# A recommendation network on one core: the transposes of successive groups in one run, layer 0 outputs in two buffers

## The chip, the core and the metric

The kernel runs on 1 core of one Trainium2 chip. The metric is device time in microseconds (us), lower is better. The kernel before took 169.09 us as the median of 3 runs (167.89, 170.09 and 169.09).

## What is computed

A network of the DLRM kind over 512 samples. Each sample has 13 dense values and 26 indices, one per embedding table of 12,500 rows by 128 float32 values. Everything is float32.

```python
x = relu(dense_x @ bot_w0.T + bot_b0)        # 13 -> 512
x = relu(x @ bot_w1.T + bot_b1)              # 512 -> 256
x = relu(x @ bot_w2.T + bot_b2)              # 256 -> 128
ly = vmap(lambda W, idx: W[idx])(emb_W, lS_i)            # 26 gathered rows of 128
T = concatenate([x[:, None, :], transpose(ly)], axis=1)  # [512, 27, 128]
Z = einsum('bid,bjd->bij', T, T)
R = concatenate([x, Z[:, _LI, _LJ]], axis=1)             # 128 + 351 products below the diagonal
z = relu(R @ top_w0.T + top_b0)              # 479 -> 1024, "layer 0"
z = relu(z @ top_w1.T + top_b1)              # 1024 -> 1024, "layer 1"
p = sigmoid(z @ top_w2.T + top_b2)           # 1024 -> 1
```

## The kernel before

There is no scheduler: the order on each engine is the order in which the program is written, and semaphores join the engines. After the bottom network (lines 372 to 390) the 512 samples are worked through in BLOCKS = 16 groups of Q = 32. For group m the stages are these, and each ends with an increment of a semaphore for which the next engine waits:

1. POOL gathers the embedding rows, 6.5 gathers a group on average (lines 212 to 217), without waiting for anybody once the indices are there. Halves h = 0 (4 gathers) and h = 1 (2 gathers in odd groups, 3 in even ones, where the third holds tables 24 and 25 of two groups) have a semaphore each.
2. PE transposes the rows into the PSUM banks em0 and em1: `embeddings(m, h)`, L351. ACT copies em0 to `vecs` (L230), DVE copies em1 (L321, and in even groups L323 and L326 for the shared tables and for x).
3. PE makes the products of each sample into `zb`, L404, and ACT copies them to `zs` (L255).
4. PE transposes `zs` (L424), ACT and DVE copy (L260, L261, L333, L334), PE transposes again (L433), DVE copies to `r` (L338).
5. Layer 0: PE multiplies x by its part of the weights (L414, ahead of L424) and `r` by the rest (L443). ACT applies relu into `h0` (L265).
6. PE transposes `h0` into the bank ht (L454), and ACT copies it to `h0_t` (L236, function `high`).
7. Layer 1: eight steps of 4 matmuls each, `layer1(m, first, end)`, L367. Stationary is a 32 column piece of `h0_t`, moving are 256 columns of `w1`, and the four matmuls of a step lie on the four column quarters of the array. DVE then adds the bias and takes the dot product with the last weights (L310, L312).

Layer 1 of a group depends on nothing of the next group, so its steps are used as filling: the code of group m holds the steps of group m - 1 at six places, wherever PE would else wait for ACT or DVE. The table HELD = (0, 2, 3, 5, 6, 7, 8) says which: steps 0 and 1 ahead of L404, step 2 behind it, 3 and 4 behind L424, 5 behind L433, 6 behind L443, 7 behind L454. `h0_t` is one buffer, so `high(m)` waits for `l1_mm >= m`, that is for step 7 of group m - 1 (line 235), and step 0 of group m waits for `high(m)` (line 361). On ACT `embeddings(m + 1)` stands behind `high(m)`.

In the program a step has 4 matmuls. The trace has two records for each float32 matmul on a column quarter (8 records a step, 64 a group), and one for each transpose of 128x128.

Of the kernel before, what the change touches and what calls it, by code (L numbers as in the profile page):

```python
# [7 lines left out]
ACT = mybir.ActivationFunctionType  # L8
ALU = mybir.AluOpType

P = 128
# [5 lines left out]
Q = 32  # L17
S = P // Q
BLOCKS = B // Q
# [19 lines left out]
HC = H // P  # L39
NJ = H // S  # L40
NI = NJ // P
# [1 line left out]
C0, C1 = BOT0 // P, BOT1 // P  # L43
W1_DMAS = 4
KCS = [(i, j) for i in range(NI) for j in range(S)]
HELD = (0, 2, 3, 5, 6, 7, 8)


def program(nc, idx, bot_first, bot_biases, bot_rest, top_w0x_t, top_w0z_t, top_w1_t, top_rest, emb, out):
    with ExitStack() as ctx:  # L50
        def sb(name, shape, dt=F32):
            return ctx.enter_context(nc.sbuf_tensor(name, shape, dt))
# [33 lines left out]
        feat = sb("feat", [M, S, KZ])  # L86
        r = sb("r", [KZ + 1, FC, S, GB])
        h0 = sb("h0", [P, NJ])
        h0_t = sb("h0_t", [P, NI, S, Q])
        h1 = sb("h1", [P, NJ])  # L90
        junk = sb("junk", [P, NJ])
        dots = sb("dots", [P, BLOCKS])
# [7 lines left out]
        ht = bank("ht")  # L100
        l1 = [bank(f"l1{i}") for i in range(2)]
# [23 lines left out]
        l1_mm = sem("l1_mm")  # L125
# [93 lines left out]
        @block.scalar  # L219
        def _(act):  # L220
            def relu_bias(dst, src, bias):
                nc.scalar.activation(dst, src, ACT.Relu, bias=bias).then_inc(bot_act, 1)  # L222

            def embeddings(m):
                act.wait_ge(em_mm, 2 * m + 1)
                if m == 0:
                    act.wait_ge(cleared, 1)
                if m >= BUFS:
                    act.wait_ge(z_mm, m - BUFS + 1)
                nc.scalar.activation(em_dst(m, 0), em_src(0), ACT.Copy).then_inc(em_act, 1)  # L230

            def high(m):
                act.wait_ge(ht_mm, m + 1)
                if m > 0:
                    act.wait_ge(l1_mm, m)
                nc.scalar.activation(h0_t.rearrange("p i j u -> p (i j u)"), ht[:, 0:NI * P], ACT.Copy)\  # L236
                    .then_inc(ht_act, 1)

            act.wait_ge(bot1_in, 16)
            act.wait_ge(bot_mm, 1)  # L240
            relu_bias(bx0[:, 0, :], zb[:, :], bb0[:, 0:1])
            act.wait_ge(bot_mm, 3)
            relu_bias(bx0[:, 2, :], ht[:, :], bb0[:, 2:3])
            act.wait_ge(bot_mm, C0 + 1)
            relu_bias(bx1[:, 0, :], l1[0][:, :], bb1[:, 0:1])
            embeddings(0)
            act.wait_ge(bot_mm, C0 + C1 + 1)
            relu_bias(x_t[:, :], zb[:, :], bb2[:, 0:1])
            for m in range(BLOCKS):
                if m > 0:  # L250
                    embeddings(m)
                act.wait_ge(z_mm, m + 1)
                if m > 0:
                    act.wait_ge(ra_mm, m)
                nc.scalar.activation(zs[:, 1:NF, :].rearrange("p f g -> p g f"),  # L255
                                     zb[:, 0:GB * TABLES].rearrange("p (g f) -> p g f", f=TABLES), ACT.Copy).then_inc(z_act, 1)
                act.wait_ge(ra_mm, m + 1)
                if m > 0:
                    act.wait_ge(rb_mm, m)
                nc.scalar.activation(feat_of(0), ra_out(0), ACT.Copy)  # L260
                nc.scalar.activation(feat_of(1), ra_out(1), ACT.Copy).then_inc(ra_act, 1)  # L261
                act.wait_ge(l0_mm, m + 1)
                if m > 0:
                    act.wait_ge(ht_mm, m)
                nc.scalar.activation(h0[:, :], l0[:, 0:NJ], ACT.Relu).then_inc(h0_act, 1)  # L265
                high(m)
            act.wait_ge(rest_in, 16)
            act.wait_ge(lt_mm, 1)
            nc.scalar.activation(probs[:, :], zb[0:BLOCKS, 0:Q], ACT.Sigmoid, bias=b2_col[0:BLOCKS, 0:1])\  # L269
                .then_inc(probs_done, 1)  # L270
# [73 lines left out]
        def _(pe):  # L344
# [9 lines left out]
            def layer1(m, first, end):  # L354
                if m < 0:
                    return
                for at in range(first, end):
                    i, j = KCS[at]
                    c = j * NI + i
                    if at == 0:  # L360
                        pe.wait_ge(ht_act, m + 1)
                        if m > 1:
                            pe.wait_ge(l1_read, m - 1)
                    if m == 0:
                        pe.wait_ge(w1_in[c * W1_DMAS // HC], 16)
                    for n in range(S):
                        last = nc.tensor.matmul(l1[m % 2][n * Q:(n + 1) * Q, 0:NJ], h0_t[:, i, j, :],  # L367
                                                w1[:, c, n * NJ:(n + 1) * NJ], start=(at == 0), stop=(at == HC - 1))
                if end == HC:
                    last.then_inc(l1_mm, 1)  # L370
# [14 lines left out]
            for c in range(C1):  # L385
                pe.wait_ge((bot_act, bot_dve)[c], 3)
                last = nc.tensor.matmul(zb[:, :], bw2[:, c, :], bx1[:, c, :], start=(c == 0), stop=(c == C1 - 1))  # L387
                if c == 0:
                    embeddings(0, 0)
            last.then_inc(bot_mm, 1)  # L390

            for m in range(BLOCKS):
                embeddings(m, 1)
                layer1(m - 1, HELD[0], HELD[1])
                pe.wait_ge(em_act, m + 1)
                pe.wait_ge(em_dve, m + 1)
                if m == 0:
                    pe.wait_ge(cleared, 1)
                else:
                    pe.wait_ge(z_act, m)  # L400
                for g in range(GB):
                    for s in range(S):
                        v = vecs[:, m % BUFS * Q + s * GB + g, :]
                        last = nc.tensor.matmul(zb[s * Q:(s + 1) * Q, g * TABLES:(g + 1) * TABLES], v, v[:, 1:NF],  # L404
                                                start=True, stop=True)
                last.then_inc(z_mm, 1)
                layer1(m - 1, HELD[1], HELD[2])

                if m == 0:
                    pe.wait_ge(w0x_in, 16)  # L410
                else:
                    pe.wait_ge(h0_act, m)
                for j in range(S):
                    nc.tensor.matmul(l0[j * Q:(j + 1) * Q, 0:NJ], x_t[:, m * Q:(m + 1) * Q],  # L414
                                     w0x[:, j * NJ:(j + 1) * NJ], start=True, stop=False)

                pe.wait_ge(z_act, m + 1)
                if m > 0:
                    pe.wait_ge(r_dve, m)
                for t in range(max(map(len, RA_GROUPS))):  # L420
                    for a, ks in enumerate(RA_GROUPS):
                        if t < len(ks):
                            k = ks[t]
                            last = nc.tensor.matmul(ra_out(a)[:, :, INSIDE[k]:INSIDE[k] + COUNT[k]],  # L424
                                                    zs[:, FC * k:FC * (k + 1), :], ident_s[:, :, 0:COUNT[k]],
                                                    start=True, stop=True)
                last.then_inc(ra_mm, 1)
                layer1(m - 1, HELD[2], HELD[3])

                pe.wait_ge(ra_act, m + 1)  # L430
                pe.wait_ge(ra_dve, m + 1)
                for s in range(S):
                    last = nc.tensor.transpose(rb[0:KZ, s * M:(s + 1) * M], feat[:, s, :], ident[0:M, 0:M])  # L433
                last.then_inc(rb_mm, 1)
                layer1(m - 1, HELD[3], HELD[4])

                if m == 0:
                    pe.wait_ge(w0z_in, 16)
                pe.wait_ge(r_dve, m + 1)
                for c in range(FC):  # L440
                    k = KZ + 1 if c == 0 else KZ
                    for j in range(S):
                        last = nc.tensor.matmul(l0[j * Q:(j + 1) * Q, 0:NJ], r[0:k, c, :, :],  # L443
                                                w0z[0:k, c, j * NJ:(j + 1) * NJ], start=False, stop=(c == FC - 1))
                last.then_inc(l0_mm, 1)
                layer1(m - 1, HELD[4], HELD[5])
                if m < BLOCKS - 1:
                    embeddings(m + 1, 0)

                pe.wait_ge(h0_act, m + 1)  # L450
                if m > 0:
                    pe.wait_ge(ht_act, m)
                for i in range(NI):
                    last = nc.tensor.transpose(ht[:, i * P:(i + 1) * P], h0[:, i * P:(i + 1) * P], ident[:, :])  # L454
                last.then_inc(ht_mm, 1)
                layer1(m - 1, HELD[5], HELD[6])

            layer1(BLOCKS - 1, 0, HC)
            pe.wait_ge(fold_step, 2)
            pe.wait_ge(dots_done, BLOCKS)  # L460
# [54 lines left out]
```

## Time and profile before

| | us |
|---|---|
| median of 3 runs | 169.09 |
| lowest and highest | 167.89, 170.09 |
| profiled execution, its own time | 167.63 |
| its span, first to last instruction | 165.7 |

The span is 1.9 us shorter than the time of the same execution. Engines are PE (matmul), PEld (weight load of TensorE, overlaps PE), DVE, ACT, POOL and SP. In a timeline, instructions of one line that follow each other are merged: the row has their start, the time from the first one's start to the last one's end, and their count. As matmuls are pipelined, the distance between the starts of two rows says what a piece of work takes, and the length of a row includes the way through the array of its last matmul. Ends of matmuls are modelled.

### The profile page before, as it was taken

What the parts mean: (1) busy time and instruction counts of PE and PEld (TensorE: products, weight loads), DVE (VectorE), ACT (ScalarE), POOL (GpSimd) and SP (SyncE); (2) the same over time, 40 slices, a digit from 0 to 9 for tenths busy, and PEclk for the clock granted to TensorE, in tenths of its full rate; (3) what the DMA queues carried; (4) which work ended last, traced back from release to release, by engine and by line L of the source; (5) the groups of instructions that cost most, each with busy time, mean ns of one, the idle gap of its engine ahead of it and who ended that gap; (6) DMA issues with size and microseconds to landing.
All of it is one profiled execution on the core that took longest, in us unless ns stands there. A gap on an engine that the chain in (4) does not pass through costs nothing.

```text
span 165.7 us, 6803 instructions
## 1 busy us (share of the span) xinstructions
PE 148.9 (90%) x3078; PEld 85.7 (52%) x3078; DVE 39.0 (24%) x140; ACT 43.7 (26%) x103; POOL 101.0 (61%) x118
## 2 busy tenths in 40 slices
PE   0599958999999999999999999999999999999880
PEld 0144435656565656555556656565656565656340
DVE  2300321213030403132223222221204040404210
ACT  0411323232231403132222232323223141414103
POOL 6777777777777777777777777777777720000000
PEclk9999999999999999999999999999999999999996
DMA  4999993221222122212122212222222210000000
GB/s 132 377 402 381 407 369 72 51 63 51 51 58 60 48 55 66 51 48 65 52 52 58 56 48 64 54 51 56 58 51 53 59 38 4 4 0 6 4 0 1
DMA packets 4973, 14.85 MB, mean 90 GB/s; under 512 B 2129, under 2 KB 2129, under 8 KB 4305
## 3 DMA queue, kind: packets, MB, share of 16 engines
q0 software_dynamic: 3328, 6.82, 16.3%
q1 hardware_dynamic: 1616, 7.60, 12.1%
q8 instruction: 24, 0.39, 1.0%
q14 instruction: 5, 0.03, 0.1%
HBM read 14.41 MB, written 0.00 MB: 87 GB/s over the span
## 4 chain that ended last, share of the span: by engine, by line
PE 86%; ACT 7%; issue 2%; DMA 2%; DVE 1%; ACTq 0%; SPq 0%; DVEq 0%
PE l L367 39%; PE l L443 13%; PE zb L404 7%; PE em L351 6%; PE l L381 6%; PE l L414 4%; ACT h_t L236 4%; PE rr L433 3%; PE rr L424 3%; PE ht L454 2%; DMA bot_a<-in_bot_first 2%; PE zb L375 1%; PE zb L387 1%; ACT L269 1%; ACT L222 1%
## 5 line engine op out<-in xcount | busy, mean ns | idle before, releaser
L215 POOL DMA_INDIRECT rows<-in_emb,idx_all x104 | 98.5, 947 | 31.9 <-issue 31.4
L367 PE MATMUL l<-w,h_t 128*32 128x256 f32 x1024 | 76.9, 384 | 2.8 <-ACT h_t L236 2.2
L367 PEld LDWEIGHTS l<-w,h_t 128*32 128x32 f32 x1024 | 29.8, 109 | 18.3 <-ACT h_t L236 6.8
L443 PE MATMUL l<-w0z,r 126*32 126x256 f32 (+1 forms) x384 | 23.7, 379 | 0.4 <-DVE r L338 0.4
L321 DVE COPY vecs<-em 128x256 f32<-128x256 f32 x16 | 6.8, 426 | 58.0 <-PE em L351 58.0
L351 PE MATMUL em<-ident,rows 128*128 128x128 f32 x104 | 18.2, 288 | 0.0
L351 PEld LDWEIGHTS em<-ident,rows 128*128 128x128 f32 x104 | 11.0, 141 | 13.0 <-issue 13.0
L265 ACT ACTIVATE h<-l 128x256 f32<-128x256 f32 x16 | 6.1, 384 | 41.1 <-PE l L443 41.1
L404 PEld LDWEIGHTS zb<-vecs 128*32 128x32 f32 x1024 | 13.5, 109 | 5.3 <-issue 2.6
L443 PEld LDWEIGHTS l<-w0z,r 126*32 126x32 f32 (+1 forms) x384 | 11.1, 109 | 10.0 <-DVE r L338 3.9
L404 PE MATMUL zb<-vecs 128*32 128x26 f32 x1024 | 14.8, 194 | 1.1 <-issue 0.9
L255 ACT ACTIVATE zs<-zb 128x208 f32<-128x208 f32 x16 | 8.9, 553 | 25.9 <-PE zb L404 25.9
L414 PE MATMUL l<-w0x,x_t 128*32 128x256 f32 x128 | 12.6, 379 | 0.0
L333 DVE COPY feat<-rr 24x124 f32<-24x124 f32 x16 | 4.5, 281 | 32.9 <-PE rr L424 32.9
L236 ACT ACTIVATE h_t<-ht 128x256 f32<-128x256 f32 x16 | 6.1, 384 | 22.5 <-PE l L367 22.0
L381 PE MATMUL l<-bx,bot_c 128*128 128x512 f32 x16 | 9.2, 742 | 2.2 <-ACT bx L222 2.2
L230 ACT ACTIVATE vecs<-em 128x512 f32<-128x512 f32 x16 | 10.1, 629 | 4.0 <-PE em L351 4.0
L424 PEld LDWEIGHTS rr<-ident,zs 128*24 128x24 f32 x288 | 6.0, 102 | 5.8 <-ACT zs L255 5.8
L433 PEld LDWEIGHTS rr<-ident,feat 24*126 24x126 f32 x64 | 5.1, 136 | 7.0 <-ACT feat L261 3.8
L310 DVE TENSOR_TENSOR h<-l,rest 128x256 f32<-128x256 f32 x16 | 6.7, 416 | 6.5 <-PE l L367 6.5
L381 PEld LDWEIGHTS l<-bx,bot_c 128*128 128x128 f32 x16 | 3.8, 242 | 8.4 <-issue 8.4
L424 PE MATMUL rr<-ident,zs 128*24 128x32 f32 (+8 forms) x288 | 7.4, 214 | 0.6 <-ACT zs L255 0.5
(50 smaller groups left out, 78.5 us busy)
## 6 DMA issues: line engine op xcount, KB each, us to landing
w<-in_top_w_t SPq DMA_DIRECT2D x4, 1024.0 KB, 15.5
rows<-in_emb,idx_all POOLq DMA_INDIRECT x104, 3.2
w0z<-in_top_w0z_t SPq DMA_DIRECT2D x1, 1536.0 KB, 10.0
bot_c<-in_bot_rest SPq DMA_DIRECT2D x1, 640.0 KB, 5.2
w0x<-in_top_w0x_t SPq DMA_DIRECT2D x1, 512.0 KB, 5.7
bot_a<-in_bot_first SPq DMA_DIRECT2D x1, 320.0 KB, 3.1
rest<-in_top_rest SPq DMA_DIRECT2D x1, 256.5 KB, 20.4
idx_raw<-in_idx SPq DMA_DIRECT2D x1, 52.0 KB, 1.9
```

What stands on the lines that cost most here:

```text
L215: nc.gpsimd.indirect_dma_start(rows[:, c, :], None, emb, bass.IndirectOffsetOnAxis(idx_all[:, c:c + 1], 0))\
L230: nc.scalar.activation(em_dst(m, 0), em_src(0), ACT.Copy).then_inc(em_act, 1)
L236: nc.scalar.activation(h0_t.rearrange("p i j u -> p (i j u)"), ht[:, 0:NI * P], ACT.Copy)\
L255: nc.scalar.activation(zs[:, 1:NF, :].rearrange("p f g -> p g f"), zb[:, 0:GB * TABLES].rearrange("p (g f) -> p g f", f=TABLES), ACT.Copy) ...
L351: last = nc.tensor.transpose(em[h][:, j * P:(j + 1) * P], rows[:, c, :], ident[:, :])
L367: last = nc.tensor.matmul(l1[m % 2][n * Q:(n + 1) * Q, 0:NJ], h0_t[:, i, j, :], w1[:, c, n * NJ:(n + 1) * NJ], start=(at == 0), stop=(at = ...
L381: last = nc.tensor.matmul(b[:, :], bw1[:, c, i * P:(i + 1) * P], bx0[:, c, :], start=(c == 0), stop=(c == C0 - 1))
L404: last = nc.tensor.matmul(zb[s * Q:(s + 1) * Q, g * TABLES:(g + 1) * TABLES], v, v[:, 1:NF], start=True, stop=True)
L414: nc.tensor.matmul(l0[j * Q:(j + 1) * Q, 0:NJ], x_t[:, m * Q:(m + 1) * Q], w0x[:, j * NJ:(j + 1) * NJ], start=True, stop=False)
L424: last = nc.tensor.matmul(ra_out(a)[:, :, INSIDE[k]:INSIDE[k] + COUNT[k]], zs[:, FC * k:FC * (k + 1), :], ident_s[:, :, 0:COUNT[k]], start ...
L433: last = nc.tensor.transpose(rb[0:KZ, s * M:(s + 1) * M], feat[:, s, :], ident[0:M, 0:M])
L443: last = nc.tensor.matmul(l0[j * Q:(j + 1) * Q, 0:NJ], r[0:k, c, :, :], w0z[0:k, c, j * NJ:(j + 1) * NJ], start=False, stop=(c == FC - 1))
```

## The change

PE: both halves of the row transposes of group m + 1 now stand around the transposes of `h0` of group m, in one run: em0, ht, em1. Before, step 7 of layer 1 of group m - 1 stood between ht and em1. The new table (AFTER_Z, AFTER_RA, AFTER_RB, AFTER_L0 = 1, 3, 4, 5) puts one step behind L404, two behind L424, one behind L433, one behind L443, and the last three (5, 6, 7) behind the run, ahead of L404 of the next group; these belong to group m - 2, seen from the group m whose L404 follows.

`h0_t` becomes two buffers, used by turns. `high(m)` now waits for `l1_mm >= m - 1`, the end of layer 1 of group m - 2. On ACT, `embeddings(m + 1)` moves ahead of `high(m)`. DVE, POOL and SP keep their order. No instruction is added or left out on any engine.

```diff
-HELD = (0, 2, 3, 5, 6, 7, 8)
+AFTER_Z, AFTER_RA, AFTER_RB, AFTER_L0 = 1, 3, 4, 5
...
-        h0_t = sb("h0_t", [P, NI, S, Q])
+        h0_t = [sb(f"h0_t{i}", [P, NI, S, Q]) for i in range(2)]
...
                 act.wait_ge(ht_mm, m + 1)
-                if m > 0:
-                    act.wait_ge(l1_mm, m)
-                nc.scalar.activation(h0_t.rearrange("p i j u -> p (i j u)"), ht[:, 0:NI * P], ACT.Copy)\
+                if m > 1:
+                    act.wait_ge(l1_mm, m - 1)
+                nc.scalar.activation(h0_t[m % 2].rearrange("p i j u -> p (i j u)"), ht[:, 0:NI * P], ACT.Copy)\
                     .then_inc(ht_act, 1)
...
             for m in range(BLOCKS):
-                if m > 0:
-                    embeddings(m)
                 act.wait_ge(z_mm, m + 1)
...
                 nc.scalar.activation(h0[:, :], l0[:, 0:NJ], ACT.Relu).then_inc(h0_act, 1)
+                if m < BLOCKS - 1:
+                    embeddings(m + 1)
                 high(m)
...
+            embeddings(0, 1)
             for m in range(BLOCKS):
-                embeddings(m, 1)
-                layer1(m - 1, HELD[0], HELD[1])
+                layer1(m - 2, AFTER_L0, HC)
                 pe.wait_ge(em_act, m + 1)
                 pe.wait_ge(em_dve, m + 1)
...
-                layer1(m - 1, HELD[1], HELD[2])
+                layer1(m - 1, 0, AFTER_Z)
...
-                layer1(m - 1, HELD[2], HELD[3])
+                layer1(m - 1, AFTER_Z, AFTER_RA)
...
-                layer1(m - 1, HELD[3], HELD[4])
+                layer1(m - 1, AFTER_RA, AFTER_RB)
...
-                layer1(m - 1, HELD[4], HELD[5])
+                layer1(m - 1, AFTER_RB, AFTER_L0)
                 if m < BLOCKS - 1:
                     embeddings(m + 1, 0)
...
                 last.then_inc(ht_mm, 1)
-                layer1(m - 1, HELD[5], HELD[6])
-
+                if m < BLOCKS - 1:
+                    embeddings(m + 1, 1)
+
+            layer1(BLOCKS - 2, AFTER_L0, HC)
             layer1(BLOCKS - 1, 0, HC)
```

What this does to the order on PE, from layer 0 of an even group to the products of the odd group behind it (em and ht are the banks of the transposes, h_t is `h0_t`, l a bank of layer 0 or 1, zb the products). Before:

```order
L443 MATMUL l<-w0z,r 32x256 x12
L367 MATMUL l<-w,h_t 32x256 x4
L351 MATMUL em<-ident,rows 128x128 x4
L454 MATMUL ht<-ident,h 128x128 x2
L367 MATMUL l<-w,h_t 32x256 x4
L351 MATMUL em<-ident,rows 128x128 x2
L367 MATMUL l<-w,h_t 32x256 x8
L404 MATMUL zb<-vecs 32x26 x32
```

And in the changed kernel, at the same place:

```order
L443 MATMUL l<-w0z,r 32x256 x12
L367 MATMUL l<-w,h_t 32x256 x4
L351 MATMUL em<-ident,rows 128x128 x4
L454 MATMUL ht<-ident,h 128x128 x2
L351 MATMUL em<-ident,rows 128x128 x2
L367 MATMUL l<-w,h_t 32x256 x12
L404 MATMUL zb<-vecs 32x26 x32
```

The four layer 1 matmuls between the two runs of transposes have joined the eight behind them. The count up to L404 is the same, 16 of L367 in both.

On ACT, between relu of layer 0 and the copy of the products, before:

```order
L265 ACTIVATE h<-l 128x256
L236 ACTIVATE h_t<-ht 128x256
L230 ACTIVATE vecs<-em 128x32x16
L255 ACTIVATE zs<-zb 128x8x26
```

And in the changed kernel, where the same operations have the lines L263, L230, L236 and L253:

```order
L263 ACTIVATE h<-l 128x256
L230 ACTIVATE vecs<-em 128x32x16
L236 ACTIVATE h_t<-ht 128x256
L253 ACTIVATE zs<-zb 128x8x26
```

The copy of the embeddings and the copy of the transposed layer 0 output have changed places.

## Rows read from the trace of the kernel before

**Rows 1.** Page: engines, the span in 40 slices, and the last chain by line.

```profile
PE 148.9 (90%) x3078; PEld 85.7 (52%) x3078; DVE 39.0 (24%) x140; ACT 43.7 (26%) x103; POOL 101.0 (61%) x118
...
PE   0599958999999999999999999999999999999880
...
PEclk9999999999999999999999999999999999999996
...
PE l L367 39%; PE l L443 13%; PE zb L404 7%; PE em L351 6%; PE l L381 6%; PE l L414 4%; ACT h_t L236 4%; PE rr L433 3%; PE rr L424 3%; PE ht L454 2%; DMA bot_a<-in_bot_first 2%; PE zb L375 1%; PE zb L387 1%; ACT L269 1%; ACT L222 1%
```

**Rows 2.** Waits: engine, line, what it waited for: us in total, times, longest.

```profile
ACT h_t L236 <- PE l L367: 22.0, 15, 1.5
...
PEld l L367 <- ACT h_t L236: 6.8, 16, 1.0
...
PE l L367 <- ACT h_t L236: 2.2, 9, 0.6
```

**Rows 3.** Timeline of PE, group 8 to group 9: start, us, what, count.

```profile
87.06 0.66 PE L351 MATMUL em<-ident,rows 128*128 128x128 f32 x4
87.56 0.38 PE L454 MATMUL ht<-ident,h 128*128 128x128 f32 x2
87.87 0.64 PE L367 MATMUL l<-w,h_t 128*32 128x256 f32 x8
88.44 0.55 PE L351 MATMUL em<-ident,rows 128*128 128x128 f32 x3
89.07 1.07 PE L367 MATMUL l<-w,h_t 128*32 128x256 f32 x16
89.96 0.96 PE L404 MATMUL zb<-vecs 128*32 128x26 f32 x62
```

**Rows 4.** Timeline of ACT and DVE over the same stretch.

```profile
86.77 0.38 ACT L265 ACTIVATE h<-l 128x256 f32<-128x256 f32 x1 [2.55 <-PE l L443]
88.64 0.38 ACT L236 ACTIVATE h_t<-ht 128x256 f32<-128x256 f32 x1 [1.48 <-PE l L367]
88.92 0.63 ACT L230 ACTIVATE vecs<-em 128x512 f32<-128x512 f32 x1
91.29 0.56 ACT L255 ACTIVATE zs<-zb 128x208 f32<-128x208 f32 x1 [1.75 <-PE zb L404]
...
89.02 0.42 DVE L321 COPY vecs<-em 128x256 f32<-128x256 f32 x1 [3.90 <-PE em L351]
89.36 0.28 DVE L323 COPY vecs<-em 128x128 f32<-128x128 f32 x1
89.56 0.22 DVE L326 COPY vecs<-x_t 128x64 f32<-128x64 f32 x1
```

**Rows 5.** Timeline, group 7 to group 8 (two row transposes).

```profile
79.13 0.64 PE L367 MATMUL l<-w,h_t 128*32 128x256 f32 x8
...
79.70 0.44 PE L351 MATMUL em<-ident,rows 128*128 128x128 f32 x2
...
80.33 1.07 PE L367 MATMUL l<-w,h_t 128*32 128x256 f32 x16 [0.20 <-ACT h_t L236]
...
81.22 0.95 PE L404 MATMUL zb<-vecs 128*32 128x26 f32 x62
```

**Rows 6.** Timeline, group 0 to group 1, where no layer 1 work stands between.

```profile
27.18 0.44 PE L454 MATMUL ht<-ident,h 128*128 128x128 f32 x2
...
27.45 0.38 PE L351 MATMUL em<-ident,rows 128*128 128x128 f32 x2
...
27.87 0.42 DVE L321 COPY vecs<-em 128x256 f32<-128x256 f32 x1 [2.84 <-PE em L351]
...
28.09 1.07 PE L367 MATMUL l<-w,h_t 128*32 128x256 f32 x16 [0.25 <-ACT h_t L236]
...
28.98 0.98 PE L404 MATMUL zb<-vecs 128*32 128x26 f32 x63
```

**Rows 7.** Timeline, the last group.

```profile
155.73 0.44 PE L454 MATMUL ht<-ident,h 128*128 128x128 f32 x2
...
156.10 0.64 PE L367 MATMUL l<-w,h_t 128*32 128x256 f32 x8
...
157.30 3.66 PE L367 MATMUL l<-w,h_t 128*32 128x256 f32 x64 [0.56 <-ACT h_t L236]
```

**Rows 8.** Timeline, the products of group 15, when the gathers have ended.

```profile
150.26 0.71 PE L404 MATMUL zb<-vecs 128*32 128x26 f32 x62
...
151.04 0.56 ACT L255 ACTIVATE zs<-zb 128x208 f32<-128x208 f32 x1 [1.20 <-PE zb L404]
```

**Rows 9.** The gathers' line: durations min/median/max, first and last start.

```profile
L215 POOL DMA_INDIRECT rows<-in_emb,idx_all x104: 940/944/1107, 4.0 to 133.0; - x104
...
DMA to landing us min/median/max: 2.5/3.2/6.8
```

**Rows 10.** Windows: length, busy us (x) by engine, PEclk, DMA share, GB/s.

```profile
26.40:28.00 1.60, 1.44 (x16) 0.84 (x8) 0.13 (x1) 0.73 (x3) 1.05 (x2) 1.00 0.20 46
```

More of the change, by code:

```diff
@@ L366, in layer1 @@
                     for n in range(S):
-                        last = nc.tensor.matmul(l1[m % 2][n * Q:(n + 1) * Q, 0:NJ], h0_t[:, i, j, :],
+                        last = nc.tensor.matmul(l1[m % 2][n * Q:(n + 1) * Q, 0:NJ], h0_t[m % 2][:, i, j, :],
                                                 w1[:, c, n * NJ:(n + 1) * NJ], start=(at == 0), stop=(at == HC - 1))
```

## The prediction

> **What bounds the kernel now.** I read the page first. PE is busy 90% of the span, its row of slices is full from the eighth to the last but two, and the chain that ended last is PE work for the most part, layer 1 (L367) ahead of all. One entry in that chain is not PE's: ACT's copy into `h0_t` (L236), 4% of the span [rows 1]. So PE sets the pace, and time can only come from work that PE no longer does, or from gaps in its stream. The change removes no instruction, so gaps are what I look for.
>
> Then the waits. L236 waited 22.0 us in 15 waits for PE's L367, while TensorE's weight loads of L367 waited 6.8 us in 16 for L236, and PE itself 2.2 us in 9 [rows 2]. That is a circle: PE finishes step 7 of layer 1, only then may ACT overwrite `h0_t`, and only then can PE start step 0 of the next group.
>
> The timeline of one group's end shows it [rows 3, 4]. PE starts four row transposes at 87.06, the `h0` transposes at 87.56, step 7 of layer 1 (8 records) at 87.87, three row transposes at 88.44, steps 0 and 1 (16 records) at 89.07, and the products at 89.96. ACT's L236 runs from 88.64 to 89.02, though the `h0` transposes had ended at 87.94: it waited for step 7. PE resumes at 89.07, 0.05 us after it.
>
> **What the pieces cost.** Eight more records of L367 lengthen a row from 0.64 to 1.07, so 8 records are 0.43 us of array time. Rows of four and three transposes are 0.66 and 0.55 long [rows 3], rows of two 0.44 [rows 5], so a transpose is 0.11 us. Now the steps between the starts of rows 3:
> - step 7 to the second run of transposes: 88.44 - 87.87 = 0.57, of which 0.43 is work. Going over from quarter-array matmuls to full-array transposes costs 0.14.
> - `h0` transposes to step 7: 87.87 - 87.56 = 0.31, of which 0.22 is work. Going back costs 0.09.
> - three transposes to step 0: 0.63, of which 0.33 is work and 0.09 the way back. 0.21 is the wait for L236. With two transposes the same step is 80.33 - 79.70 = 0.63 too [rows 5], with 0.22 of work: 0.32 of wait. The chain over ACT fixes both at the same length.
>
> **The sum for one group.** From the first transpose of the run to the products it is now 89.96 - 87.06 = 2.90. In the changed kernel: four transposes up to the `h0` transposes 0.50 (unchanged, the relu on ACT ends at 87.15 in either order); `h0` to em1 transposes 27.45 - 27.18 = 0.27, the only such neighbours before [rows 6]; three transposes and the way back 0.33 + 0.09 = 0.42, or 0.31 for two; 24 records of L367 where 16 take 0.89 to the products, so 0.89 + 0.43 = 1.32. Together 2.51 with three transposes, 2.40 with two. The gain is 0.39 or 0.50. The boundary occurs 14 times (into groups 2 to 15), seven of each kind: 7 x 0.39 + 7 x 0.50 = 6.23 us.
>
> The Trainium skill says the same of the cause of 0.14 and 0.09: its page "TensorEngine Tiling (Array Packing)", section Key Properties, states that changing the tiling mode drains TensorE. By that rule alone, two changes fewer per group, the gain would be the 14 x 0.23 of the first rival; the rows have the wait on top.
>
> **What must stay hidden.** *The copies ahead of the products.* DVE's L321 starts 0.58 after the first em1 transpose and L326 ends at 89.78, so 1.34 after it [rows 4]; the new cover is 0.42 + 1.32 = 1.74. Slack 0.4 less a semaphore's 0.07 or so. In odd groups DVE has L321 alone, 0.42. ACT copies em0 from about 0.7 to 1.3 us after the run's start and then does L236, 0.38, to about 1.7; the products start at 2.4 and step 0 of the new group only behind them. I cost these at nothing. Were the cover gone, each 0.1 us past the slack would cost 0.7 us in even groups. *DVE's dot product* of group m - 2 now waits for the 24 records and runs beside the products; 0.9 us of it end about 3.5 us after the run's start, the next copies (L333) come at about 4.7. *Behind L404* one step stands as before, so the waits for L255 keep their cover, and so do the places behind L424, L433 and L443, which keep 16, 8 and 8 records.
>
> **The ends.** Group 1: products at 28.98 now, behind 16 records that waited for L236. In the changed kernel nothing stands between, and the products wait for DVE's copy, 27.87 + 0.42 = 28.29 [rows 6], so about 28.36: 0.62 earlier. The 16 records are not lost, they are done at the end: there 24 records stand at 156.10 instead of 8, take 3 x 0.43 = 1.29, and L236 no longer waits for them, so the last 64 start at 157.39 where they start at 157.30 now [rows 7]: 0.09 later. Net gain 0.53.
>
> **One loss.** While gathers run, the products take longer: from the first record of L404 to ACT's L255 91.29 - 89.96 = 1.33 [rows 3, 4], against 151.04 - 150.26 = 0.78 when they have ended [rows 8]. Why, the trace doesn't say. The last gather starts at 133.0 whatever PE does [rows 9]. The products of group 13 start at 133.80 and are fast; shifted 6 us ahead they fall among the gathers and lose 0.55.
>
> Sum: 6.23 + 0.53 - 0.55 = 6.2 us. The profiled execution took 167.63 (span 165.7), which gives 161.4 (span 159.5). That execution is at the low end: with the three runs the mean of the four is 168.7. From that mean 162.5, and this is my number.
>
> **The rivals.**
> *Only the changes of array form are won* (the wait for L236 is replaced by another of its length: PE arrives earlier and meets late copies, or instructions that are not there yet). For it speaks that the products are slowed by something outside PE already; against it the slack above. 14 x 0.23 + 0.53 = 3.8 with no loss by the shift, 163.9, or 164.9 from the mean: about 2.2%, at the edge. With the shift's loss, or less than that won, it is within 2%.
> *The gathers become the bound.* 104 in 130 us is 1.25 each, 8.1 us a group [rows 9]; a group takes 8.74 now (79.13 to 87.87 in rows 5 and 3), 8.3 after. Still slower than the gathers, so their lead never shrinks. If they bound all the same, the end would be at 133.0 + 3.2 plus what lies behind the last em1 transposes, some 17 us: a span of 153, below the forecast. No bound here.
> *The products stop being slow.* If the longer stretch of large matmuls ahead of them helps, up to 12 x 0.55 = 6.6 us more: 156. Groups with 16 records ahead and group 1 with a stall ahead are slow alike, so I hardly believe it.
> *Slower: the clock falls.* The granted clock is in its top tenth in every slice but the last [rows 1], the level of 2.4 GHz. The run grows from six transposes to eight or nine, and if the clock fell to 1.2 GHz behind it, the 24 records would take 1.29 more in each of 14 groups: 18 us, 179. It decides from 6.2 / 14 = 0.44 us per group on, a third of that stretch. Against it: between groups 0 and 1 eight transposes stand in a row, with 1.00 granted there [rows 10].
> The page "TensorE: Matmul & The Clock Gate" of the Trainium skill, Part 4, states that a transpose doesn't count as busy for the clock, which speaks for this rival; the trace has only the one such place, and there it doesn't agree.
>
> **How the numbers follow.** Forecast 0.76 (own range 160.5 to 164.5: 0.02 us more or less per change of form, half the wait left, the spread of runs). Only the changes of form or less 0.15 (164.5 to 168). Products faster 0.05 (155 to 160). Slower 0.04. The gathers have no time of their own. The range from 159.8 to 165.5 leaves out the two tails and the lower half of the first rival. About 2% is what a measurement of this kernel can tell from none: 165.7 against the median of 169.09. Faster by more 0.85, within 0.11, slower 0.04.
>
> **What would show it.** Right: the wait of L236 for L367 gone, the run em0, ht, em1 about 1.2 us from its first transpose to the first L367 behind it, then 24 records of L367, products 2.4 to 2.5 us after the run's start, period 8.3 while gathers run. Wrong: L404 with a wait for the copies (L321, L326 or L230), that run longer than 1.3 us, a step from L404 to L255's start other than 1.33, or a granted clock below 1.00.

## The result

The changed kernel takes 159.63 us, median of 4 runs (158.42 to 162.96), beside 168.49 for the kernel before. The ratio is 0.948, 95% interval 0.942 to 0.954: 8.9 us less, where I forecast 6.2 and 162.5 us. The ratio leaves out the slow executions, such as the one of 162.96, in which TensorE's clock was lower for a while. A second measurement gave 159.00 beside 167.54, ratio 0.950 (0.947 to 0.954). The direction was right; the time lies just outside the low end of the range, 159.8.

### The profile page after: what moved, and what is told of

It is laid out like the page before. It is cut to its first block, busy times and chain, and to the rows that moved or that the text cites. A ratio compares the mean times of both kernels' runs of the same rounds, so it can differ in the third digit from the quotient of the medians.

```text
span 161.1 us, 6802 instructions
## 1 busy us (share of the span) xinstructions
PE 145.8 (90%) x3078; PEld 90.3 (56%) x3078; DVE 40.7 (25%) x140; ACT 43.5 (27%) x103; POOL 101.3 (63%) x118
## 4 chain that ended last, share of the span: by engine, by line
PE 89%; ACT 4%; DMA 2%; issue 2%; DVE 1%; SPq 0%; ACTq 0%; DVEq 0%
PE l L367 37%; PE l L443 14%; PE em L351 9%; PE zb L404 8%; PE l L381 6%; PE rr L433 4%; PE l L414 3%; PE rr L424 3%; PE ht L454 2%; DMA bot_a<-in_bot_first 2%; ACT zs L253 2%; PE zb L375 1%; PE zb L387 1%; ACT L269 1%; ACT L222 1%
## 5 line engine op out<-in xcount | busy, mean ns | idle before, releaser
L367 PE MATMUL l<-w,h_t 128*32 128x256 f32 x1024 | 72.2, 386 | 0.1
L367 PEld LDWEIGHTS l<-w,h_t 128*32 128x32 f32 x1024 | 31.0, 110 | 13.2 <-issue 2.7
L443 PE MATMUL l<-w0z,r 126*32 126x256 f32 (+1 forms) x384 | 25.0, 394 | 0.4 <-DVE r L338 0.4
L321 DVE COPY vecs<-em 128x256 f32<-128x256 f32 x16 | 6.8, 427 | 50.0 <-PE em L351 50.0
L351 PE MATMUL em<-ident,rows 128*128 128x128 f32 x104 | 18.1, 289 | 0.0
L263 ACT ACTIVATE h<-l 128x256 f32<-128x256 f32 x16 | 6.1, 384 | 42.5 <-PE l L443 42.5
L443 PEld LDWEIGHTS l<-w0z,r 126*32 126x32 f32 (+1 forms) x384 | 11.4, 112 | 10.5 <-DVE r L338 3.9
L253 ACT ACTIVATE zs<-zb 128x208 f32<-128x208 f32 x16 | 8.9, 555 | 29.4 <-PE zb L404 29.4
L351 PEld LDWEIGHTS em<-ident,rows 128*128 128x128 f32 x104 | 12.2, 145 | 7.6 <-issue 7.6
L404 PEld LDWEIGHTS zb<-vecs 128*32 128x32 f32 x1024 | 13.5, 112 | 5.0 <-issue 1.1
L404 PE MATMUL zb<-vecs 128*32 128x26 f32 x1024 | 14.0, 196 | 1.5 <-issue 1.5
L230 ACT ACTIVATE vecs<-em 128x512 f32<-128x512 f32 x16 | 10.2, 635 | 13.2 <-PE em L351 13.2
L381 PE MATMUL l<-bx,bot_c 128*128 128x512 f32 x16 | 9.7, 778 | 2.2 <-ACT bx L222 2.2
L414 PE MATMUL l<-w0x,x_t 128*32 128x256 f32 x128 | 11.1, 395 | 0.0
L424 PEld LDWEIGHTS rr<-ident,zs 128*24 128x24 f32 x288 | 7.0, 106 | 5.8 <-ACT zs L253 5.6
L433 PEld LDWEIGHTS rr<-ident,feat 24*126 24x126 f32 x64 | 5.3, 140 | 7.3 <-ACT feat L259 7.3
L424 PE MATMUL rr<-ident,zs 128*24 128x20 f32 (+8 forms) x288 | 7.7, 219 | 0.8 <-ACT zs L253 0.4
L433 PE MATMUL rr<-ident,feat 24*126 24x24 f32 x64 | 6.8, 222 | 1.1 <-DVE feat L334 0.9
```

The lines of the kernel that those rows point to most:

```text
L351: last = nc.tensor.transpose(em[h][:, j * P:(j + 1) * P], rows[:, c, :], ident[:, :])
L381: last = nc.tensor.matmul(b[:, :], bw1[:, c, i * P:(i + 1) * P], bx0[:, c, :], start=(c == 0), stop=(c == C0 - 1))
```

## The profile after

These rows are of a second profiled execution of the changed kernel, whose span is 156.6 us (165.7 before). In the first one TensorE's clock fell for a while near the start; that is taken up at the end. The page's head and its chain by line, for [rows 1]:

```profile
span 156.6 us, 6802 instructions
...
PE 141.6 (90%) x3078; PEld 87.4 (56%) x3078; DVE 40.7 (26%) x140; ACT 43.5 (28%) x103; POOL 101.3 (65%) x118
...
PE l L367 38%; PE l L443 13%; PE em L351 9%; PE zb L404 7%; PE l L381 5%; PE l L414 4%; PE rr L433 4%; PE rr L424 4%; PE ht L454 2%; DMA bot_a<-in_bot_first 2%; PE zb L375 1%; PE zb L387 1%; ACT L269 1%; ACT L222 1%; ACT zs L253 1%
```

The copy into `h0_t` has left the chain, and so have its waits: of those in [rows 2] none is left in the list of the changed kernel. The timeline of PE, ACT and DVE at the end of group 8 (its counterparts are [rows 3, 4] with three transposes and [rows 5] with two, as here; start, us, what, count):

```profile
89.44 0.62 PE L367 MATMUL l<-w,h_t 128*32 128x256 f32 x8
...
89.98 0.66 PE L351 MATMUL em<-ident,rows 128*128 128x128 f32 x4
90.48 0.38 PE L454 MATMUL ht<-ident,h 128*128 128x128 f32 x2
90.68 0.63 ACT L230 ACTIVATE vecs<-em 128x512 f32<-128x512 f32 x1 [0.61 <-PE em L351]
90.70 0.38 PE L351 MATMUL em<-ident,rows 128*128 128x128 f32 x2
...
91.01 1.50 PE L367 MATMUL l<-w,h_t 128*32 128x256 f32 x24
91.11 0.43 DVE L321 COPY vecs<-em 128x256 f32<-128x256 f32 x1 [3.07 <-PE em L351]
91.20 0.37 ACT L236 ACTIVATE h_t<-ht 128x256 f32<-128x256 f32 x1
92.01 0.94 POOL L215 DMA_INDIRECT rows<-in_emb,idx_all  x1 [0.30 <-issue]
92.33 0.77 PE L404 MATMUL zb<-vecs 128*32 128x26 f32 x64
...
92.99 0.64 PE L367 MATMUL l<-w,h_t 128*32 128x256 f32 x8
...
93.14 0.56 ACT L253 ACTIVATE zs<-zb 128x208 f32<-128x208 f32 x1 [1.56 <-PE zb L404]
93.26 1.02 POOL L215 DMA_INDIRECT rows<-in_emb,idx_all  x1 [0.30 <-issue]
```

From the first transpose to the products it is 92.33 - 89.98 = 2.35 us; the prediction had 2.40 for two transposes. DVE's copy ends at 91.54, ACT's em0 copy at 91.31, both well ahead of the products. That part went as written.

The last two rows are what did not. From L404 to ACT's L253 it is 93.14 - 92.33 = 0.81, with gathers running on POOL. The prediction had 1.33 for every group while they run. One group later it is 1.37:

```profile
99.57 0.94 POOL L215 DMA_INDIRECT rows<-in_emb,idx_all  x1 [0.30 <-issue]
100.24 1.01 PE L404 MATMUL zb<-vecs 128*32 128x26 f32 x64
...
100.82 0.94 POOL L215 DMA_INDIRECT rows<-in_emb,idx_all  x1 [0.30 <-issue]
...
101.61 0.55 ACT L253 ACTIVATE zs<-zb 128x208 f32<-128x208 f32 x1 [2.23 <-PE zb L404]
```

The difference between the two is where they fall in the rhythm of the gathers, which start every 1.25 us. At 92.33 the last gather began 0.32 us earlier, at 100.24 0.67 us earlier, and the second one meets the end of one gather and the start of the next. I read that distance ("phase") and the time from L404 to ACT's copy for every group of this execution, of the kernel before and of the one with two buffers only (below), while gathers ran:

| phase of L404, us | L404 to ACT's copy, us |
|---|---|
| 0.09 to 0.16 | 0.91 to 0.95 |
| 0.24 to 0.36 | 0.78 to 0.81, twice 1.05 and 1.07 |
| 0.39 to 0.56 | 1.02 to 1.06 |
| 0.61 to 0.87 | 1.29 to 1.37 |
| 0.96 to 1.25 | 1.01 to 1.21 |

The added time is not all PE's. Group 3 of the changed kernel, phase 0.46:

```profile
43.38 0.77 PE L404 MATMUL zb<-vecs 128*32 128x26 f32 x64
...
44.17 1.16 POOL L215 DMA_INDIRECT rows<-in_emb,idx_all  x1 [0.30 <-issue]
...
44.44 0.56 ACT L253 ACTIVATE zs<-zb 128x208 f32<-128x208 f32 x1 [1.81 <-PE zb L404]
```

L404's row is as long as in the cheap group at 92.33 (0.77), and yet ACT's copy starts 1.06 after it instead of 0.81. In the dear group at 100.24 the row is longer as well, 1.01. Its single records have one pause of 0.21 us, which begins 1.17 us after the last gather's start, 0.08 ahead of the next one's; in groups 2, 5, 8 and 12 of the kernel before a pause of 0.17 to 0.20 begins at 1.17 to 1.20. So a part of the delay is a pause in PE's stream, and the rest lies between PE's last record and ACT's start. "Products" below means the whole of it, L404 to ACT's copy.

In the kernel before, groups 2 to 12 all have a phase of 0.77 to 0.87, and a dear time, 1.29 to 1.33. One of them:

```profile
80.44 0.94 POOL L215 DMA_INDIRECT rows<-in_emb,idx_all  x1 [0.30 <-issue]
...
81.69 0.94 POOL L215 DMA_INDIRECT rows<-in_emb,idx_all  x1 [0.30 <-issue]
...
82.54 0.55 ACT L255 ACTIVATE zs<-zb 128x208 f32<-128x208 f32 x1 [1.74 <-PE zb L404]
```

Its L404 starts at 81.22 [rows 5]. I don't take it for chance that all groups are alike: from group 3 to 13 the starts of L404 lie 8.76 us apart, which is 7 gather periods (8.75). Undisturbed a group takes 8.23, as groups 13 to 15 show. The products are delayed by about 0.55 at phases of 0.61 to 0.82, by 0.52 at 0.85 and by 0.30 at 1.09: a group that comes later in the period is delayed less, so the phase is drawn to the point where 8.23 plus the delay, 0.52, is seven periods. In the changed kernel L404 starts at 43.38 in group 3 and at 124.69 in group 13: 8.13 a group, 6.5 periods (8.13). The expectation on record for this execution was 13 periods, 16.25, for two groups, against 8.3 for each group if the price were fixed; two took 16.26. The phases go by turns, 0.33 and 0.97 in groups 4 to 8, 0.66 and 0.14 in groups 10 to 14. Spread phases delay a group by about 0.3 on average: 8.13 - 7.84 here and, in kernels below, 8.40 - 8.10 and 8.55 - 8.23. So the changed kernel pays what is usual, and the kernel before paid more, 0.53 in each group. I had taken the 1.33 for a price; it was the state of a beat. That is theory A of the experiments. Theory B is the prediction's: a fixed price for each group while gathers run.

## Experiments: the beat

**Second buffer alone.** The order of the kernel before, with the wait taken out of the circle.

```diff
-        h0_t = sb("h0_t", [P, NI, S, Q])
+        h0_t = [sb(f"h0_t{i}", [P, NI, S, Q]) for i in range(2)]
...
-                if m > 0:
-                    act.wait_ge(l1_mm, m)
+                if m > 1:
+                    act.wait_ge(l1_mm, m - 1)
```

> The kernel before with only the second buffer for the transposed layer 0 output; the order of work stays. Theory A (beat with the gathers): the products of a group (L404 to ACT's copy) take 0.8 to 1.4 us depending on where they fall in the 1.25 us period of the gathers, so that the group's time is drawn to multiples of it. Without the wait for L236 a group needs 7.96 us undisturbed; put through the durations by phase that the two traces show, groups average about 8.3 while gathers run, and the time falls by 4.5 to 5.5 us, to about 163 (ratio 0.97). Theory B (fixed price of 1.33 us per group's products): only the wait goes, 14 x 0.27 less about 0.5, 3.3 us or ratio 0.98. Theory C (the wait is replaced by another): no change.

Measured: 163.03 us, ratio 0.973 (0.971 to 0.974). In its profile:

```profile
86.39 0.55 PE L351 MATMUL em<-ident,rows 128*128 128x128 f32 x3
...
86.87 1.07 PE L367 MATMUL l<-w,h_t 128*32 128x256 f32 x16
```

Three transposes to step 0 take 0.48 instead of 0.63 in [rows 3], and the weight loads of L367 wait 0.8 us for L236 in all, where it was 6.8 [rows 2]. The chain over ACT no longer fixes the length. Groups 3 to 13 take 8.40 on average with phases all over the period. So half of the gain of the change comes from the buffer alone, 4.6 us, more than the 14 x 0.27 = 3.7 that the wait was worth: theory A's number, not B's. One premise of both numbers was wrong. The wait for L236 is in part replaced by another: in every even group DVE's L326 now ends 0.10 us ahead of L404 (0.18 in the kernel before), and the groups behind the gathers take 7.97 (14 to 15) and 8.48 (13 to 14, of which 0.25 is a delay by a gather), 8.10 on average and not the 7.96 of the expectation. Apart from the gathers the buffer is then worth 14 x 0.13 = 1.8 us, and 2.8 of the 4.6 are the beat's. That theory A's total came out so well is partly luck.

**New order with one buffer.**

```diff
-        h0_t = [sb(f"h0_t{i}", [P, NI, S, Q]) for i in range(2)]
+        h0_t = sb("h0_t", [P, NI, S, Q])
...
-                if m > 1:
-                    act.wait_ge(l1_mm, m - 1)
+                if m > 0:
+                    act.wait_ge(l1_mm, m)
```

> The changed kernel with one buffer again: high(m) waits for the end of layer 1 of group m - 1, but in the new order that ends ahead of the products and step 0 of group m stands behind them. If the new order alone removes the wait, the time is that of the changed kernel (ratio 0.94 to 0.955). If the second buffer is needed, step 0 waits and 0.2 to 0.3 us a group come back: ratio 0.965 to 0.975.

Measured: 160.41 us, ratio 0.956 (0.954 to 0.959), against 0.948 and 0.950 of the changed kernel. The order alone takes the copy out of PE's way nearly as well:

```profile
85.69 0.83 PE L404 MATMUL zb<-vecs 128*32 128x26 f32 x64
...
86.00 0.39 ACT L236 ACTIVATE h_t<-ht 128x256 f32<-128x256 f32 x1 [1.43 <-PE l L367]
86.44 0.64 PE L367 MATMUL l<-w,h_t 128*32 128x256 f32 x8
86.57 0.56 ACT L253 ACTIVATE zs<-zb 128x208 f32<-128x208 f32 x1 [0.18 <-PE zb L404]
```

L236 waits for the three late steps and then runs beside the products; it ends at 86.39, 0.05 us before step 0 starts. The products' time is never below 0.88 here while gathers run. Once the order is new, the second buffer is worth less than one per cent (0.6 to 0.8).

**Useless work ahead of the products.** Four matmuls, 0.43 us of array time, in both kernels:

```diff
+                if m > 0:
+                    for j in range(S):
+                        nc.tensor.matmul(l0[j * Q:(j + 1) * Q, 0:NJ], x_t[:, m * Q:(m + 1) * Q],
+                                         w0x[:, j * NJ:(j + 1) * NJ], start=True, stop=True)
                 pe.wait_ge(em_act, m + 1)
```

> The kernel before with four useless matmuls (8 records, 0.43 us of array time) ahead of the products of each group from group 1 on, written into the layer 0 bank that is started anew afterwards. Theory A (beat with the gathers): a group needs 8.66 us undisturbed and still takes 7 gather periods, 8.74, while gathers run; only group 1 and those after the last gather pay: 1.3 to 2 us in all, ratio 1.01. Theory B (fixed price for the products): 15 x 0.43 = 6.4 us, ratio 1.038.

> The changed kernel with the same four useless matmuls ahead of the products. Theory A: 7.78 + 0.43 = 8.21 us undisturbed, which is drawn to 7 gather periods, 8.74, as the kernel before was: 12 x 0.62 + 3 x 0.43 = 8.7 us more than the changed kernel, about the time of the kernel before (ratio 0.99 to 1.0). Theory B: 6.4 us more than the changed kernel, ratio 0.985.

On the kernel before: 170.53 us, ratio 1.018 (1.014 to 1.022), 2.9 us for 6.4 us of work. Groups 3 to 12 take 8.86 instead of 8.76, at phases of 0.11 to 0.20 instead of 0.8: of 0.43 us more work a group 0.10 shows while gathers run. That is seven gathers for each group still, but their period has grown; it is now the gathers that give way:

```profile
89.86 0.95 POOL L215 DMA_INDIRECT rows<-in_emb,idx_all  x1 [0.30 <-issue]
91.11 1.15 POOL L215 DMA_INDIRECT rows<-in_emb,idx_all  x1 [0.30 <-issue]
...
92.57 0.95 POOL L215 DMA_INDIRECT rows<-in_emb,idx_all  x1 [0.30 <-issue]
```

The gather at 91.11, beside the products from 91.30, lasts 1.15 instead of 0.95, and the next comes at 92.57, 1.46 later. Theory A had forecast 1.3 to 2 us in all, since it let the gathers keep their 1.25; 2.9 is above that, and far below the 6.4 of theory B, which is out. On the changed kernel: 164.31 us, ratio 0.980 (0.977 to 0.983), some 5 us more, 8.53 a group. Theory A's number (8.7 us more, a fall into the seven period state) was wrong and B's 6.4 nearer. The phases wander there (0.20, 0.95, 0.85, 0.54 and round again), so this work costs nearly its own length. Behind the last gather a group takes 8.16 there (138.85 to 147.01). That lacks 0.59 to 8.75, a little more than the largest delay seen, 0.56; the kernel before with this work takes 8.66 and lacks 0.09. It fits a beat that holds a kernel only where the delays can fill the distance to a whole number of periods.

**Without the gathers.** Both kernels gather for four groups only and then transpose those rows again. The outputs are not the reference's.

```diff
-            for m in range(BLOCKS):
+            for m in range(4):
                 for h in range(2):
...
-                cols = cols_of(m, h)
-                pe.wait_ge(row_in[2 * m + h], 16 * len(cols))
+                cols = cols_of(m % 4, h)
+                pe.wait_ge(row_in[2 * (m % 4) + h], 16 * len(cols))
```

> The kernel before with gathers for the first four groups only; later groups transpose the rows of those again, so the output is not the reference's. The gathers end at about 37 us. If they are what slows the products, groups 2 to 12 take 8.23 us instead of 8.75: 11 x 0.53 = 5.8 us less, about 162 (ratio 0.965). If not, the time stays (ratio 1.0).

> The changed kernel, likewise with gathers for the first four groups only; the output is not the reference's. Theory A: 7.8 us a group from group 2 on, 13 x 0.3 = 4 us less than the changed kernel, about 156 (ratio 0.93); and the distance to the kernel before without gathers is then the plain sum of the prediction, 6.23 + 0.53 less one group, about 6.2. Theory B (the distance of the two kernels has another cause than the products): the distance stays at 7.5 to 9 us.

Measured: 161.60 us (ratio 0.964, 0.961 to 0.968) and 155.37 us (0.931, 0.925 to 0.936). From group 3 on the products of the first take 0.78 or 0.79 in each group and a group takes 8.23; those of the second take 0.81, and a group 7.84:

```profile
95.17 0.71 PE L404 MATMUL zb<-vecs 128*32 128x26 f32 x62
...
95.95 0.56 ACT L255 ACTIVATE zs<-zb 128x208 f32<-128x208 f32 x1 [1.20 <-PE zb L404]
```

```profile
98.33 0.77 PE L404 MATMUL zb<-vecs 128*32 128x26 f32 x64
99.14 0.56 ACT L253 ACTIVATE zs<-zb 128x208 f32<-128x208 f32 x1 [1.68 <-PE zb L404]
```

(The first pair is of the kernel before without gathers, the second of the changed one.) The two are 6.2 us apart. With gathers they are 8.5 to 8.9 apart. So the missing 2.3 to 2.7 us are the gathers' interference, of which the kernel before suffers more. (That 6.2 is also the total of the prediction is luck: without gathers its loss of 0.55 does not arise, and its sum is 6.23 + 0.53 = 6.8. The clock fell for about 3 us in the profiled execution of the kernel before without gathers, but little of the distance is due to it: the other three executions have a median of 161.27, 5.9 above the changed kernel's.)

**A slower gather, first attempt.** A memset of one element on POOL behind every second gather.

```diff
                             .then_inc(row_in[2 * m + h], 16)
+                        if c % 2:
+                            nc.gpsimd.memset(scr[0:1, c:c + 1], 0.0)
```

> The kernel before with a tiny memset on POOL behind every second gather, which makes the gathers' mean period longer by perhaps 0.05 to 0.1 us (from 1.25 to about 1.33). Theory A (beat): 7 such periods would be 9.2 us, too far above the 8.23 us that a group needs undisturbed (8.23 + 0.57 at most), so the kernel can't stay where every group's products meet a gather's end; it falls to a mixture with 0.1 to 0.3 us less a group: although the gathers are slower, the time falls by 1.5 to 3 us (ratio 0.985). Theory B (the gathers slow the products by a fixed amount): time unchanged or, with the gathers ending some us later, 0.5 us longer (ratio 1.0 to 1.005).

The premise failed: the memset went into the pause between two gathers and their period stayed 1.25 us.

```profile
79.33 0.94 POOL L216 DMA_INDIRECT rows<-in_emb,idx_all  x1 [0.31 <-issue]
80.27 0.09 POOL L220 MEMSET scr<- 1x1 f32 x1
80.58 0.95 POOL L216 DMA_INDIRECT rows<-in_emb,idx_all  x1 [0.21 <-issue]
```

167.53 us, ratio 0.999 (0.997 to 1.001). It still shows one thing: this execution began with group 0 at phase 1.10, not 0.78. Group 1 was at 1.13 (1.09 in the kernel before), group 3 at 0.75, and the rest at 0.68 to 0.75, 8.75 a group. The beat draws it there from another start.

**A slower gather, second attempt.** The same with a memset of 128x192, 0.27 us, which is longer than the pause allows.

```diff
                             .then_inc(row_in[2 * m + h], 16)
+                        if c % 2:
+                            gp.wait_ge(scr_done, done)
+                            nc.gpsimd.memset(scr[:, :], 0.0).then_inc(scr_done, 1)
+                            done += 1
```

> The kernel before with a memset of 128x192 on POOL behind every second gather, longer than the pause between two gathers, so that their mean period grows from 1.25 to some 1.30 to 1.37 us. Theory A (beat): seven such periods are over 9.1 us and out of reach for a group that needs 8.23 to 8.8, so the products no longer all meet a gather's end; groups take 8.4 to 8.6 while gathers run. Although the gathers are slower and end some 8 us later, the time falls by 1.5 to 3 us (ratio 0.983 to 0.99). Theory B (a fixed amount for each group while gathers run): one group more is slow, 0.5 us longer (ratio 1.003).

```profile
79.26 0.94 POOL L218 DMA_INDIRECT rows<-in_emb,idx_all  x1 [0.30 <-issue]
80.21 0.27 POOL L223 MEMSET scr<- 128x192 f32 x1
80.64 0.95 POOL L218 DMA_INDIRECT rows<-in_emb,idx_all  x1 [0.16 <-issue]
```

The 104 gathers now start 1.32 us apart on average, 7 us more in all, and the kernel is faster: 165.60 us, ratio 0.991 (0.988 to 0.995). Groups 3 to 13 take 8.55 instead of 8.76. The gain is 1.5 us, the low end of the forecast and small, but the interval excludes none, and it has the sign that only theory A gives: more work on POOL, less time.

## Experiments: what in a gather disturbs the products

Two variants of the changed kernel, from group 4 on, both with the rows of the first four groups transposed again. The first gathers 32 floats a row instead of 128; the second puts a memset of POOL's in each gather's place.

```diff
-                        nc.gpsimd.indirect_dma_start(rows[:, c, :], None, emb,
+                        n = D if m < 4 else 32
+                        nc.gpsimd.indirect_dma_start(rows[:, c, 0:n], None, emb if m < 4 else emb.rearrange("r (k d) -> (r k) d", k=4),
```

```diff
+                        if m >= 4:
+                            gp.wait_ge(scr_done, done)
+                            nc.gpsimd.memset(scr[:, :], 0.0).then_inc(scr_done, 1)
+                            done += 1
+                            continue
```

> The changed kernel, from group 4 on each gather brings 32 floats a row instead of 128 (the table seen as rows of 32), and the rows of the first four groups are transposed again; the output is not the reference's. A quarter of the bytes, as many gathers and as many descriptors. If the bytes moved disturb the products, they take 0.8 us everywhere from group 5 on and the time is that of the kernel without gathers (155.4). If the making and starting of a gather does, the products still take 0.8 to 1.4 by phase, and the time is that of the changed kernel (159).

> The changed kernel, from group 4 on each gather replaced by a memset of 128x1024 on POOL (no transfer), the rows of the first four groups are transposed again; the output is not the reference's. If POOL's own activity on its memory port disturbed the products, they would be slow still and the time near 159. If it takes a gather's descriptors or transfer, 0.8 us everywhere and 155.4.

The narrow gathers: 159.72 us, ratio 0.953 (0.946 to 0.961), products of 0.81 to 1.37 us by phase as in the changed kernel, 0.97 and 1.37 by turns at the end. A quarter of the bytes changes nothing. The memsets: 155.50 us, ratio 0.928 (0.924 to 0.932), products of 0.78 to 0.81 us in every group from 3 on, as without gathers, though POOL is busy throughout (MEMSET, 955 ns each). So it is neither the amount of data nor what a memset of POOL does, but something that a gather of 128 rows has, wide or narrow, and a memset has not: the making and starting of its transfers, or the transfers themselves, whose number stayed the same. Which of these, and why the products feel it, stays open. No other stage is slower while gathers run, as far as the timelines show: without them a group of the kernel before is 0.53 shorter, and the products with ACT's copy account for 0.54.

## Experiments: one step more behind the products

As ACT's copy comes late in dear phases and L424 waits for it, a step of layer 1 moved behind the products might be free.

```diff
-AFTER_Z, AFTER_RA, AFTER_RB, AFTER_L0 = 1, 3, 4, 5
+AFTER_Z, AFTER_RA, AFTER_RB, AFTER_L0 = 2, 4, 5, 6
```

> The changed kernel with two steps of layer 1 behind the products instead of one, and two instead of three ahead of them (table 2, 4, 5, 6). If PE is itself free while the products are slow and only waits for ACT's late copy, the additional step lies in that wait: 0.2 to 0.4 us less in each slow group, 2 to 3 us in all (ratio 0.93). If PE is busy or held up itself, nothing is won, and the thinner cover ahead of the products costs up to 0.1 us in even groups (ratio 0.95).

It is slower than either expectation: 163.69 us, ratio 0.973 (0.968 to 0.979), 4 to 5 us above the changed kernel. Groups take 7.9 to 8.4 or 8.8 to 9.3, mostly by turns, also when the gathers have ended, and some of the long ones have a gap like this:

```profile
89.46 0.44 PE L424 MATMUL rr<-ident,zs 128*24 128x104 f32 x16
...
90.65 1.07 PE L367 MATMUL l<-w,h_t 128*32 128x256 f32 x15 [0.57 <-issue]
...
91.65 0.42 PE L433 MATMUL rr<-ident,feat 24*126 24x24 f32 x4
```

PE's layer 1 matmuls wait for nothing that the program names ("issue"). I made no run on it, and the cause is open. None of the variants that do the whole work beats the changed kernel.

## Why the prediction was wrong in size

- *The circle over L236* was read rightly. It went with the second buffer alone (6.8 us of waits to 0.8), and with the new order alone nearly so.
- *The sum for one group* held at the place for which it was made: 2.35 for 2.40 and, into even groups, 2.45 for 2.51; the `h0` to em1 step took 0.22 for 0.27. Behind the products 0.10 us a group came back: without gathers L404 to L424 takes 1.48 to 1.61 in groups 3 to 15, where it was 1.40. DVE's dot product now lies beside the products; that this is the reason is not shown. Per group the gain is 0.39 instead of 0.445 without gathers (8.23 to 7.84), 0.8 us less in all.
- *The copies hidden at nothing*: right; L326 ends 0.45 ahead of the products in even groups. The one wait of L404 for a copy is in group 1, 0.56 us, and there for ACT's L230 where I had expected DVE's L321.
- *The ends*: in the last group 88 records of L367 run in one piece from 146.90 for 4.96 us, without the wait of 0.56 of [rows 7]. Group 1 gained more than forecast, 6.72 us from group 0's products to its own instead of 7.79: of these 1.07, 0.5 is group 0's products at a cheap phase, so again the gathers.
- *"One loss"*, the term for the products while gathers run, is the step that failed. It put 1.33 on every group up to 13 in both kernels and added 0.55 for one more: in groups 2 to 14 of the changed kernel 12 x 0.55 = 6.6 us of delay. Measured: 1.08 on average in groups 2 to 13, 0.27 above the 0.81 without gathers, and 0.56 in group 14, which became dear instead (1.37): 12 x 0.27 + 0.56 = 3.8. That is 2.8 us less. Group 0's cheap phase adds 0.5, group 1's dear one (1.33, where it was 1.08) takes 0.2, and the smaller gain per group takes 0.8: 6.2 + 2.8 + 0.5 - 0.2 - 0.8 = 8.5, where 8.5 and 8.9 were measured. (The spans of the two profiled executions are 9.1 apart; 0.5 of that lies ahead of group 0's products.) I had both rows, 1.33 and 0.78, but not the period of 8.76 set against 1.25. Nor is the last gather's start fixed "whatever PE does": it is at 133.0 in the kernel before, 133.3 in the changed one and 134.3 with the useless work in the kernel before.
- *The gathers as a bound*: not as a limit on the rows, as I said. L351 never waits for a gather in the changed kernel, and the last gather starts at 133.3, the last of its transposes at 139.5. But the rival was nearer than I held: by the beat the changed kernel runs at 8.13 a group, the rate of the gathers. I compared 8.1 with 8.3 and dropped it.
- *The products stop being slow*: I gave it 0.05 on the wrong ground, a longer stretch ahead of them. Of its 6.6 us 2.8 came, through the phase.
- *Only the changes of form*: out, and *the clock behind the longer run*: no transposes in a steady group are followed by a fall.

## What to carry to other kernels

If a stage's time in a steady loop stands in a trace as one number, compare the loop's period with the periods of whatever runs beside it. Where it is a whole multiple (or, over two turns, a half one), the number may be a state and not a price: less work may bring more than its length, and more work may cost little. The price is found by taking the other stream away in both kernels and comparing those.

## What the runs showed that I had not expected

The products (64 records in 0.55 us) and the gathers disturb each other: from the first of these records to ACT's copy it is 0.8 to 1.37 us, and a gather takes 0.95 to 1.16 us. A part of the delay falls behind PE's last record. A gather of a quarter of the bytes disturbs as much.

In the first profiled execution of the changed kernel the granted clock fell between groups 0 and 2. Windows of it (length, busy us by engine, PEclk, DMA share, GB/s):

```profile
24.50:35.60 11.10, 9.50 (x150) 6.55 (x150) 1.69 (x6) 2.75 (x8) 8.36 (x10) 0.54 0.28 72
35.60:43.40 7.80, 7.80 (x193) 5.07 (x191) 2.46 (x9) 2.37 (x6) 5.97 (x7) 1.00 0.21 53
```

Between the products of groups 0 and 2 lay 18.63 us instead of 15.03, so that the stretch cost 3.6 us; its time was 162.96. PE stood still for 0.93 us ahead of L433 of group 0, around the fall, and for 0.44 ahead of L443; the second execution has nearly the same pauses, 0.81 and 0.44, and no fall, so they alone don't explain it. The kernel before without gathers had a shorter fall at the same place (0.50 from 26 to 28 us). A granted clock of 0.5 is the level of 1.2 GHz, and it comes in some executions of either order, so I don't hold it for an effect of the change.
